# Silu on ScalarE in place of half the SwiGLU products, and new engine lists

**Trace summary.** One profiled execution on the slowest core, in us unless ns is written; L12 is line 12 of the kernel. 1 busy time (PEld: TensorE's weight loads), 2 busy tenths in 40 slices (PEclk: granted clock), 3 DMA queues, 4 the chain that ended last, 5 costly groups with the idle time before them and its releaser, 6 DMA issues.

```text
span 181.7 us, 4393 instructions; the slowest of 8 cores (178.6 to 181.7 us)
## 1 busy us (share of the span) xinstructions
PE 172.5 (95%) x1148; PEld 119.2 (66%) x1148; DVE 155.2 (85%) x496; ACT 140.6 (77%) x402; POOL 121.2 (67%) x219
## 2 busy tenths in 40 slices
PE   4859999999999999999999999999999999999984
...
DVE  0575899999999989999999999999996469999930
ACT  2086999999989999999999999969978563413050
POOL 3202353959899999898997999969899953316000
PEclk9996999999999999999999999999999999999999
...
GB/s 127 203 142 145 98 5 0 179 164 170 227 133 127 219 181 236 130 205 120 206 107 205 189 212 191 186 154 170 220 187 110 32 0 2 0 4 19 10 29 61
DMA packets 21000, 23.20 MB, mean 128 GB/s; under 512 B 10360, under 2 KB 15056, under 8 KB 20976
## 3 DMA queue, kind: packets, MB, share of 16 engines
...
q10 hardware_dynamic: 2880, 0.92, 2.2%
...
## 4 chain that ended last, share of the span: by engine, by line
PE 48%; issue 12%; DVE 9%; POOL 5%; ACT 2%; DVEq 1%; POOLq 0%; ACTq 0%
PE bank L359 9%; PE bank L325 9%; PE bank L475 5%; PE bank L301 5%; DVE sc L875 4%; PE bank L461 3%; POOL sc L586 3%; PE bank L428 3%; PE bank L430 3%; POOL pT L219 2%; PE bank L280 2%; DVE w_in L898 2%; PE bank L335 2%; PE bank L282 2%; PE bank L281 2%
## 5 line engine op out<-in xcount | busy, mean ns | idle before, releaser
L666 ACT ACTIVATE sc<-sc,negmax 128x384 f32<-128x384 f32 (+3 forms) x128 | 70.3, 556 | 1.4 <-DVE negmax L875 1.3
L586 POOL TENSOR_SCALAR sc<-sc,rinv 128x384 f32<-128x384 f32 (+1 forms) x96 | 51.1, 546 | 9.6 <-DVE rinv L885 8.7
L875 DVE CUSTOM_DVE_ANT_0 sc<-bank,mask 128x384 f32<-128x384 f32 (+3 forms) x128 | 55.6, 478 | 1.9 <-PE bank L325 1.8
L325 PE MATMUL bank<-k_sb,q_sb 64*128 64x128 f32 (+3 forms) x256 | 41.4, 452 | 0.2 <-DVE negmax L875 0.2
L359 PE MATMUL bank<-pT,v 128*64 128x384 f32 (+2 forms) x248 | 35.4, 406 | 0.0
L325 PEld LDWEIGHTS bank<-k_sb,q_sb 64*128 64x128 f32 x256 | 21.6, 188 | 14.9 <-issue 9.7
L219 POOL DMA_DIRECT2D pT<-squares x48 | 24.7, 518 | 4.5 <-issue 2.5
L219 POOL DMA_DIRECT2D pT<-w_in x42 | 21.7, 519 | 5.0 <-DVE w_in L898 2.9
L666 ACT ACTIVATION_READ_ACCUMULATOR sc<-sc,negmax 128x1 f32 x128 | 24.8, 194 | 0.0
L359 PEld LDWEIGHTS bank<-pT,v 128*64 128x64 f32 x248 | 15.9, 136 | 13.4 <-issue 10.5
L898 DVE STREAM_TRANSPOSE squares<-sc 128x1024 f32<-128x1024 f32 (+1 forms) x23 | 23.4, 1042 | 1.2 <-POOL sc L586 0.4
(11 more groups left out here) (129 smaller groups left out, 294.2 us busy)
## 6 DMA issues: line engine op xcount, KB each, us to landing
...
```

The costliest lines, as they stand in the source:

```text
L325: last = nc.tensor.matmul(to[a][:, at:at + m], q_sb[rows, hs % 2, P * i:P * i + P], k_sb[rows, hs % 2, 0:m], start=True, stop=True)
L586: last = nc.gpsimd.tensor_scalar(p, p, rinv[:, h % 2, a, i:i + 1], 1.0, ALU.mult, ALU.mult)
L666: last = nc.scalar.activation(p, p, ACT.Exp, scale=-1.0, bias=negmax[:, he % 2, a, i:i + 1], accum_out=rsum[:, he % 2, a, i:i + 1])
L875: last = nc.vector.tensor_tensor_reduce(out=sc[:, h % 2, a, AT[i]:AT[i] + m], in0=bank_at[f"S{c}{a}", h][:, at:at + m], in1=mask[:, SEQ - ...
```

**Starting point.**

- time, median of 3 runs: 183.7 us (183.59 to 184.68)
- span of the profiled execution, slowest core: 181.7 us (cores 178.6 to 181.7)
- that execution's granted TensorE clock, by core: 0.991 to 1.000
- TensorE matmul busy: 172.5 us, 95%
- VectorE busy: 155.2 us, 85%
- ScalarE busy: 140.6 us, 77%
- GpSimd busy: 121.2 us, 67%

**Task.**

```python
def fp4_linear(x, w):
    xq = fp4_quant_dequant(x)          # per 16 elements: scale = max|x| / 6, nearest of 0, .5, 1, 1.5, 2, 3, 4, 6
    wq = fp4_quant_dequant(w)
    return jnp.einsum('bsk,nk->bsn', xq, wq)
...
x = x + attn(layernorm(x))             # q, k, v projections with biases, causal softmax, output projection
...
gate = fp4_linear(x, w_gate)           # x is layernorm(x) here
y = fp4_linear(x, w_up)
h = jax.nn.silu(gate) * y
return fp4_linear(h, w_down)           # added to x
```

**Patch.** From row group 1 on (`SILU_FROM = 1`), ScalarE applies Silu to the gate bank instead of Tanh, and VectorE makes one product of it and the up bank. The gate bank is free once ScalarE has read it. Row group 0 stays as it was. All four engines' lists, and the order of two stores, are laid out anew; the filler transposes of the end (`warm_end`) go from 83 to 39.

```diff
@@ -39,6 +39,7 @@
 
     LATE = (14, 15)
     PE_TURNED = ((14, 15), (15,), (15,))
+    SILU_FROM = 1
...
-                nc.tensor.matmul(take_bank("gate", k, gate_taken, k + 1)[:, 0:NI], xqT[:, j, :], wgT[:, :], start=True,
+                nc.tensor.matmul(take_bank("gate", k, tanh_done if fu >= SILU_FROM else gate_taken, k + 1)[:, 0:NI], xqT[:, j, :], wgT[:, :], start=True,
                                  stop=True).then_inc(gate_done, 1)
...
+            def silu(fu, j):
+
+                k = 2 * fu + j
+                if k == 2 * SILU_FROM:
+                    for c in range(3):
+                        act.wait_ge(exp_done[c], 2 * PAIRS)
+                act.wait_ge(gate_done, k + 1)
+                if k > 1:
+                    act.wait_ge(h_done, k - 1)
+                nc.scalar.activation(th[:, j, :], bank_at["gate", k][:, 0:NI], ACT.Silu).then_inc(tanh_done, 1)
...
+            def swiglu(fu, j):
+
+                k = 2 * fu + j
+                if fu > 1:
+                    dve.wait_ge(hq_steps[fu - 2], UNIT)
+                dve.wait_ge(tanh_done, k + 1)
+                dve.wait_ge(up_done, k + 1)
+                nc.vector.tensor_tensor(hh[:, fu % 2, NI * j:NI * j + NI], th[:, j, :], bank_at["up", k][:, 0:NI],
+                                        ALU.mult).then_inc(h_done, 1)
...
-            warm(20); x_turn(0); warm(7); biases(); project(0, 1); project(0, 0); project(1, 1); project(1, 0)
-            scores(0, 1); vproj(0); scores(0, 0); scores(0, 2); vproj(1); project(2, 0); scores(1, 0); x_turn(1)
-            project(2, 1); vproj(2); scores(1, 2); scores(1, 1); vproj(3); vproj(4); vproj(5); vproj(6); scores(2, 0)
-            scores(2, 1); project(3, 0); vproj(7); vproj(8); project(3, 1); scores(2, 2); project(4, 1); scores(3, 0)
-            scores(3, 1); scores(3, 2); vproj(9); project(4, 0); project(5, 0); values(0); scores(4, 1); scores(4, 2)
-            scores(4, 0); project(5, 1); project(6, 1); oproj(0); vproj(10); scores(5, 0); values(1); scores(5, 1)
-            scores(5, 2); project(6, 0); oproj(1); values(2); scores(6, 1); scores(6, 2); scores(6, 0); vproj(11)
-            oproj(2); project(7, 0); project(7, 1); project(8, 1); project(8, 0); values(3); scores(7, 2)
-            scores(7, 1); scores(7, 0); oproj(3); vproj(12); project(9, 1); vproj(13); values(4); scores(8, 1)
-            scores(8, 2); scores(8, 0); project(9, 0); project(10, 0); values(5); scores(9, 1); scores(9, 0)
-            scores(9, 2); oproj(4); project(10, 1); oproj(5); project(11, 0); project(11, 1); scores(10, 1)
-            scores(10, 0); values(6); scores(10, 2); scores(11, 0); scores(11, 1); values(7); project(12, 0); oproj(6)
-            oproj(7); vproj(14); vproj(15); project(12, 1); scores(11, 2); values(8); scores(12, 2); scores(12, 0)
-            scores(12, 1); project(13, 0); project(13, 1); project(14, 1); values(9); scores(13, 0); scores(13, 1)
-            project(14, 0); oproj(8); scores(13, 2); values(10); scores(14, 1); scores(14, 2); oproj(9)
-            project(15, 0); project(15, 1); values(11); scores(15, 2); scores(15, 1); ffn_weights(); oproj(10)
-            scores(14, 0); scores(15, 0); values(12); xq_turn(0); oproj(11); gate_up(0, 0); gate_up(0, 1); values(13)
-            oproj(12); turn_on_pe(15, 1, 1); turn_on_pe(15, 1, 0); oproj(13); turn_on_pe(15, 2, 1)
-            turn_on_pe(15, 2, 0); turn_on_pe(14, 0, 1); values(14); values(15); oproj(14); oproj(15); xq_turn(1)
-            turn_on_pe(14, 0, 0); turn_on_pe(15, 0, 0); turn_on_pe(15, 0, 1); gate_up(1, 0); values_late(14)
-            values_late(15); oproj_late(14); oproj_late(15); gate_up(1, 1); hq_turn(0); xq_turn(2); warm_end(5)
-            gate_up(2, 0); gate_up(2, 1); warm_end(30); xq_turn(3); warm_end(7); gate_up(3, 0); gate_up(3, 1); down(0)
-            hq_turn(1); warm_end(5); warm_end(26); down(1); hq_turn(2); down(2); hq_turn(3); down(3); warm_end(5)
-            warm_end(5)
+            warm(20); x_turn(0); warm(7); biases(); project(0, 0); project(1, 0); project(0, 1); project(1, 1)
+            scores(0, 1); scores(0, 2); scores(0, 0); project(2, 0); scores(1, 0); scores(1, 1); vproj(0); vproj(1)
+            scores(1, 2); project(2, 1); project(3, 1); vproj(2); vproj(3); vproj(4); scores(2, 1); scores(2, 2)
+            x_turn(1); project(3, 0); vproj(5); scores(2, 0); vproj(6); vproj(7); vproj(8); vproj(9); project(4, 1)
+            scores(3, 1); scores(3, 0); scores(3, 2); project(4, 0); project(5, 0); project(5, 1); values(0)
+            scores(4, 1); scores(4, 0); scores(4, 2); project(6, 0); oproj(0); vproj(10); vproj(11); values(1)
+            scores(5, 0); scores(5, 1); scores(5, 2); oproj(1); project(6, 1); project(7, 1); project(7, 0)
+            values(2); scores(6, 1); scores(6, 2); scores(6, 0); scores(7, 2); oproj(2); project(8, 1); values(3)
+            scores(7, 0); scores(7, 1); vproj(12); project(8, 0); project(9, 0); oproj(3); vproj(13); project(9, 1)
+            values(4); scores(8, 2); scores(8, 1); scores(8, 0); scores(9, 0); scores(9, 2); values(5); oproj(4)
+            scores(9, 1); project(10, 0); project(11, 0); project(10, 1); project(11, 1); oproj(5); scores(10, 2)
+            scores(10, 1); values(6); scores(10, 0); scores(11, 0); scores(11, 1); values(7); project(12, 0)
+            project(12, 1); oproj(6); oproj(7); vproj(14); vproj(15); scores(11, 2); scores(12, 2); scores(12, 1)
+            values(8); scores(12, 0); project(13, 1); project(13, 0); project(14, 0); project(14, 1); values(9)
+            scores(13, 2); scores(13, 0); scores(13, 1); scores(14, 1); scores(14, 2); values(10); oproj(8); oproj(9)
+            project(15, 1); project(15, 0); values(11); scores(15, 1); scores(15, 2); ffn_weights(); oproj(10)
+            oproj(11); values(12); scores(14, 0); scores(15, 0); xq_turn(0); oproj(12); gate_up(0, 0); gate_up(0, 1)
+            values(13); turn_on_pe(15, 1, 0); turn_on_pe(15, 2, 0); turn_on_pe(15, 2, 1); turn_on_pe(15, 1, 1)
+            oproj(13); values(14); values(15); turn_on_pe(14, 0, 0); oproj(14); oproj(15); turn_on_pe(14, 0, 1)
+            turn_on_pe(15, 0, 0); turn_on_pe(15, 0, 1); values_late(14); values_late(15); xq_turn(1); oproj_late(14)
+            oproj_late(15); gate_up(1, 0); gate_up(1, 1); hq_turn(0); xq_turn(2); warm_end(3); gate_up(2, 0)
+            gate_up(2, 1); warm_end(16); xq_turn(3); warm_end(3); gate_up(3, 0); gate_up(3, 1); down(0); hq_turn(1)
+            down(1); warm_end(13); hq_turn(2); down(2); warm_end(4); hq_turn(3); down(3)
...
-            take_turned(15, 2, 0); take_z(14); take_z(15); take_turned(14, 0, 1); take_xq(1); take_turned(14, 0, 0)
-            take_turned(15, 0, 0); tanh(1, 0); take_turned(15, 0, 1); take_z_late(14); take_z_late(15); tanh(1, 1)
-            take_xq(2); take_hq(0); tanh(2, 0); tanh(2, 1); take_xq(3); tanh(3, 0); tanh(3, 1); output(0); take_hq(1)
-            take_hq(2); output(1); take_hq(3); output(2); output(3)
+            take_turned(15, 0, 0); take_turned(15, 0, 1); take_z_late(14); take_z_late(15); take_xq(1); silu(1, 0)
+            silu(1, 1); take_xq(2); silu(2, 0); take_hq(0); silu(2, 1); take_xq(3); silu(3, 0); silu(3, 1)
+            take_hq(1); take_hq(2); output(0); output(1); take_hq(3); output(2); output(3)
...
-            residual(1); f_stats1(2); f_stats2(2); f_var(2); f_norm(2); xq_max(2); xq_scale(2); xq_inv(2)
-            swiglu1(1, 0); swiglu2(1, 0); xq_grid(2); xq_up(2); residual_late(); xq_down(2); f_stats1(3)
-            swiglu1(1, 1); f_stats2(3); swiglu2(1, 1); f_var(3); hq_max(1); f_norm(3); hq_scale(1); xq_max(3)
-            xq_scale(3); hq_inv(1); xq_inv(3); swiglu1(2, 0); swiglu1(2, 1); xq_grid(3); swiglu2(2, 0); xq_up(3)
-            swiglu2(2, 1); xq_down(3); hq_max(2); hq_unit(1); hq_sign(2); hq_grid(1); hq_sign(1); hq_up(1)
-            hq_scale(2); hq_down(1); hq_inv(2); swiglu1(3, 0); swiglu1(3, 1); swiglu2(3, 0); swiglu2(3, 1); hq_max(3)
-            hq_grid(2); hq_scale(3); hq_up(2); hq_inv(3); hq_down(2); hq_unit(3); hq_set(2); hq_grid(3); hq_up(3)
-            hq_sign(3); hq_down(3); hq_set(3)
...
+            xq_sign(1); hq_grid(0); hq_up(0); hq_down(0); residual(1); f_stats1(2); f_stats2(2); f_var(2); f_norm(2)
+            xq_max(2); xq_scale(2); xq_inv(2); residual_late(); f_stats1(3); f_stats2(3); xq_grid(2); f_var(3)
+            xq_up(2); swiglu(1, 0); xq_down(2); f_norm(3); swiglu(1, 1); xq_max(3); hq_max(1); xq_scale(3)
+            hq_scale(1); xq_inv(3); hq_inv(1); hq_unit(1); xq_grid(3); hq_grid(1); xq_up(3); hq_sign(1); xq_down(3)
+            swiglu(2, 0); hq_up(1); swiglu(2, 1); hq_down(1); hq_max(2); hq_scale(2); hq_inv(2); swiglu(3, 0)
+            swiglu(3, 1); hq_sign(2); hq_max(3); hq_grid(2); hq_scale(3); hq_up(2); hq_inv(3); hq_down(2); hq_unit(3)
+            hq_set(2); hq_grid(3); hq_sign(3); hq_up(3); hq_down(3); hq_set(3)
```

(93 more changed lines are left out.)

53 lines of the change are left out of this document (5 added, 48 removed).

**Outcome.** Change in run time: +2.1%.

| | before | after |
|---|---|---|
| time, median | 183.74 us (183.59 to 184.68) | 187.61 us (187.29 to 188.37) |
| ratio | | 1.0211, 95% interval 1.017 to 1.0252 |
| span, slowest core of the profiled execution | 181.7 us | 185.6 us |
| first eviction of values to first residual, median of 8 cores | 56.3 us | 58.9 us |
| first residual to second residual, median of 8 cores | 47.7 us | 48.7 us |

The account below looks back on a forecast made before the run. The prediction took TensorE, VectorE and ScalarE as nearly full until about 147 us and VectorE as the tail's bound. It summed 183.7 - 2.5 (tail) - 0.5 (middle) = 180.7 us, range 178.6 to 183.4 us.

Parts of the forecast that it names:

- a gain of 2.5 us in the tail: After the last output projection: fewer VectorE products, less small costs for Silu's table and the moved late residual, save 2.5 us.
- 0.5 us in the middle: From 20 to about 147 us, three engines nearly full: fewer changes between TensorE's call kinds save 0.5 us.
- 6 x 0.44 = 2.7 us off VectorE, all in the full stretch: Tail, row groups 1 to 3: six tiles need one VectorE product of 0.48 us instead of two of 0.92 us together.
- the only bound: Tail: VectorE was taken as the bound, busy 9.97 of 10 us from 160 to 170 us.
- The table load: Tail: Silu's function table, loaded once on ScalarE, idle 7.4 of 10 us there, was said to cost little.
- six fewer changes are at most 1.8 us, I take 0.5 us: TensorE's list up to the last scores: 49 changes instead of 55, under 0.3 us each, taken as 0.5 us.
- The other side: Tail clock halves with few fillers, middle lists lose a microsecond: about 186 us; slower by over 1% got chance 0.08.

**Why the prediction was wrong.**

The forecast was 180.7 us, a gain of 2.5 us in the tail and 0.5 us in the middle. Measured were 187.61 us against 183.74 us, a ratio of 1.0211 (1.017 to 1.0252).

**The main cause is the relaid lists, not Silu.** With the new lists and tanh the kernel took 1.0349 times the time before (1.0217 to 1.0481). With the old lists up to the second residual and the changed kernel's tail, Silu included, it took 0.9974 times (0.9916 to 1.0032). By medians of 8 cores, counted from ScalarE's first copy of a `values` bank, the change costs 3.1 us: 2.7 us up to the first residual (VectorE's addition of attention's output to the first batch), 1.0 us from there to the second residual (the same for the second batch), minus 0.5 us in the tail behind it. The 1.0 us is itself a loss of about 2 us in the junction, the last stretch ahead of the second residual, less about 1 us that the new order gains elsewhere. On the slowest cores, whose spans differ by 3.9 us, it is 2.7 us, and a start that came 1.1 us later, which scatters from core to core.

**The junction: not in the prediction at all, 2.1 us.** The prediction had no term for VectorE and GpSimd holding each other up. The new VectorE list puts three quantisation steps of row group 1 between the two products of row group 0, and the new GpSimd list puts a bias (1.28 us) and a normalisation (1.51 us) beside them. The three took 4.04 us instead of 1.14 us. That the engines hold each other up was shown by taking the bias away: two of the steps fell from 1.15 and 2.09 us to 0.29 and 0.43 us, while the third met the normalisation and grew from 0.80 to 1.92 us. That the place of the steps costs time was shown by moving the steps alone: the second residual came 1.7 us earlier and the ratio was 1.0085 (1.0047 to 1.0124) instead of 1.0211. And the junction alone, put into the kernel before with the new tail, brought 2.1 us of the loss back. The Trainium skill, page "SBUF — State Buffer", section "Who interferes with whom", gives the rule: VectorE instructions with two inputs in SBUF, beside a GpSimd instruction that reads SBUF, or `tensor_scalar` in its faster mode, take turns with GpSimd at one shared pair of ports, and the loser waits for a whole instruction; reductions and VectorE instructions with at most one SBUF input in the plain mode stay free of it. The trace agrees: held were `scalar_tensor_tensor` on two SBUF tiles and `tensor_scalar`; a product with PSUM (0.52 us) and a reduction (0.87 us) beside GpSimd's instructions kept their durations. One step was held longer than that, through two GpSimd instructions in a row.

**The tail: 2.5 us forecast, 0.5 us measured.** The step that failed is "6 x 0.44 = 2.7 us off VectorE, all in the full stretch" (the product is 2.64) taken as a gain in time. The work did go, even 2.9 us (5.8 to 2.9 us). But VectorE's other instructions took 2.5 us more than before: `fvar`, 2 elements, took 513 ns instead of 167 ns on average, `hq_scale` and `hq_rec`, 44 elements, 379 and 346 ns instead of 180 ns. The slowest core's stretch from the second residual to the last tile thus stayed at about 27 us (27.1 before, 26.9 after); the rest of the gain, 0.3 us by medians, came behind the last tile. Before, the two 1.39 us GpSimd instructions late in the tail ran beside the products with PSUM and a reduction, which GpSimd doesn't hold up; of these the change took half away.

Most of the 2.5 us belongs to the order, not to the fewer products: with the same new lists, but tanh and both products, `fvar`, `hq_rec`, `fn` and the first 704-wide step are stretched just as much, together 1.7 us, and only `hq_scale` and the second 704-wide step are not, 0.8 us. Nor was VectorE the only bound. With Silu alone in the old lists nothing is stretched and VectorE is busy 23.8 instead of 25.8 us in the tail, yet the tail grew from 34.1 to 35.2 us and the kernel took 1.0062 times as long (1.0012 to 1.0112): ScalarE loads Silu's table ahead of the late probabilities, so the late residual comes 1.1 us later, and TensorE's 30 fillers stand ahead of its next turn.

The table load, which the prediction took to cost little, took 1.28 us (156.22 to 157.50 us) in the changed kernel, where the late values are out by then and VectorE does not wait for it. With the old lists up to the second residual and the new tail, VectorE waited 0.96 us for the tile behind the load. The Trainium skill, page "ScalarE: Activation LUTs", section "What ACT_TABLE_LOAD costs", states 1283 ns for the load itself, as the trace has it, and about 1380 ns of drain besides; no drain shows between the load and the next activation here, which starts at 157.51 us.

**The middle: a gain of 0.5 us forecast, 2.7 us lost up to the first residual.** The step that failed is "six fewer changes are at most 1.8 us, I take 0.5 us", that is, to price the new order of the attention part by TensorE's changes between kinds of calls alone. (The lists have 53 and 48 such changes by the diff, five fewer.) The two groups of weight loads on which that price rests wait 17.9 us without a releaser in both kernels, and a third one, of the values, 3.9 instead of 5.0 us. What the reorder moved was something else: from the first copy of `values` to the first residual TensorE stood idle 2.5 us instead of 0.1 us. 1.5 us of it is a single wait, on all 8 cores, of scores for a bank that VectorE's row maxima free, and VectorE was late there because it had stood 1.32 us for GpSimd's normalised rows and then transposed them for 2.58 us. Another 0.5 us is a like wait some 7 us ahead. On core 0, from 42 to 98 us, VectorE waited 4.7 us for GpSimd's normalised rows instead of 0.8 us. Which call would have to move was not run, so the cause in the lists stays open; the waits are shown, not what would mend them. Behind the first residual the new order gains about 1 us back, outside the junction.

**The other side.** The strongest way to a slower time was put as half the clock with few fillers plus a microsecond lost in the middle, about 186 us. The second half came true, and more. The clock did not fall: on all 8 cores it is 1.00 from the second residual to TensorE's last instruction, so the 39 fillers were enough. With tanh in the same lists it did fall, on seven cores.
